# Attention edges of a two-layer graph network: four turns per loop iteration, logits' linear part in the relu columns, another order of the TensorE and ScalarE pieces

**Profiler page.** The page is one execution under the profiler, slowest core; times in us unless marked ns, Lnnn a source line. Parts: engine busy times, 40 slices in busy tenths (PEclk is TensorE's granted clock), DMA queues, the critical chain, the costliest instruction groups (busy, mean ns, idle before and its releaser), DMA issues. The chain is left out here.

```text
span 9374.4 us, 197765 instructions
## 1 busy us (share of the span) xinstructions
PE 7584.6 (81%) x48374; PEld 6171.1 (66%) x48374; DVE 7856.1 (84%) x18882; ACT 5089.8 (54%) x16555; POOL 5475.7 (58%) x5949
## 2 busy tenths in 40 slices
PE   4788888888888888888888847775688888888885
PEld 2677777777777777777777736663355555555555
DVE  3798898889888889889888865554599999999993
ACT  1455555555555555555555521111377777777771
POOL 0766666666666666666666337770277777777760
PEclk5899999999999999999999979995699999999995
DMA  1333333333333333333333236660233333333330
GB/s 69 94 92 90 89 90 90 90 89 92 90 89 91 90 90 90 90 89 91 89 90 90 67 116 181 181 181 17 51 91 89 89 89 89 88 89 89 89 79 17
DMA packets 738814, 856.42 MB, mean 91 GB/s; under 512 B 364096, under 2 KB 521408, under 8 KB 737856
## 3 DMA queue, kind: packets, MB, share of 16 engines
q0 software_dynamic: 241920, 413.20, 18.1%
q1 hardware_dynamic: 496576, 440.34, 15.7%
HBM read 704.54 MB, written 148.44 MB: 91 GB/s over the span
## 5 line engine op out<-in xcount | busy, mean ns | idle before, releaser
L475 POOL DMA_INDIRECT ae_gsrc<-tab_src,ae_idx x1616 | 1555.5, 963 | 1642.3 <-DVE ae_msg L574 871.9
L1137 POOL DMA_INDIRECT ce_node<-tab_conv,ce_idx x1808 | 1713.7, 948 | 1055.0 <-issue 631.5
L478 POOL DMA_INDIRECT ae_gdst<-tab_dst,ae_idx x1616 | 1559.7, 965 | 543.1 <-issue 542.8
L1227 PE MATMUL psum<-ce_prod,ce_plain 128*128 128x384 f32 x3616 | 1540.6, 508 | 337.9 <-DVE ce_prod L1200 275.2
L1212 ACT ACTIVATE ce_prod<-ce_raw,ce_y 128x64 f32<-128x64 f32 x5424 | 1466.4, 333 | 0.0
L619 PE MATMUL psum<-pack_sb,ae_first 128*128 128x128 f32 (+1 forms) x4848 | 848.2, 302 | 676.9 <-ACT ae_second_t L715 674.9
L619 PEld LDWEIGHTS psum<-pack_sb,ae_first 128*128 128x128 f32 (+1 forms) x4848 | 584.8, 150 | 871.0 <-ACT ae_second_t L715 851.5
L1210 ACT ACTIVATE ce_prod<-ce_raw,ce_y 128x160 f32<-128x160 f32 x1808 | 754.2, 417 | 527.7 <-DVE ce_raw L1159 527.7
L1229 PEld LDWEIGHTS psum<-ce_prod,ce_plain 128*128 128x128 f32 x3616 | 688.1, 190 | 480.0 <-issue 2.3
L636 PE MATMUL psum<-pack_sb,ae_first_t 128*128 128x196 f32 x3232 | 882.2, 355 | 3.1 <-ACT ae_first_t L711 2.0
L1227 PEld LDWEIGHTS psum<-ce_prod,ce_plain 128*128 128x128 f32 x3616 | 547.2, 191 | 484.7 <-DVE ce_plain L1188 343.0
(11 more groups left out here) (177 smaller groups left out, 19905.5 us busy)
## 6 DMA issues: line engine op xcount, KB each, us to landing
ag_val<-h_dram SPq DMA_DIRECT2D x452, 320.0 KB, 3.2
h_dram<-ae_hout SPq DMA_DIRECT2D x404, 320.0 KB, 2.8
ce_query<-in_query SPq DMA_DIRECT2D x452, 128.0 KB
ae_rin<-in_rin SPq DMA_DIRECT2D x404, 128.0 KB
ce_node<-tab_conv,ce_idx POOLq DMA_INDIRECT x1808
ae_gsrc<-tab_src,ae_idx POOLq DMA_INDIRECT x1616
ae_gdst<-tab_dst,ae_idx POOLq DMA_INDIRECT x1616
nodes<-in_x SPq DMA_DIRECT2D x2, 3920.0 KB, 13.8
```

What stands on the lines that cost most here:

```text
L475: pool.indirect_dma_start(gsrc[t.slot4][:, k, :], None, g["tab_src"], bass.IndirectOffsetOnAxis(ap=idx[t.pair][:, t.odd, k:k + 1], axis=0))\
L478: pool.indirect_dma_start(gdst[t.slot4][:, k, :], None, g["tab_dst"], bass.IndirectOffsetOnAxis(ap=idx[t.pair][:, t.odd, 4 + k:5 + k], axi ...
L1137: pool.indirect_dma_start(node[t.slot8][:, k, :], None, g["tab_conv"], bass.IndirectOffsetOnAxis(ap=idx[t.slot8][:, k:k + 1], axis=0))\
L1227: pe.matmul(b_a[t.slot], plain[t.slot4][:, k, :], prod[t.slot][:, k, 96:480], start=(k == 0), stop=False, skip_group_check=True)
```

**Starting point.**

- median of 3 runs: 9368.78 us
- the profiled execution's own time: 9376.17 us
- its span in the trace: 9374.4 us
- mean granted TensorE clock: 0.917
- busy share of the span: PE / VectorE / ScalarE / GpSimd: 81% / 84% / 54% / 58%
- DMA: 91 GB/s mean

**Reference program.**

```python
msg_s = (s_n @ Ws_src)[src] + (s_n @ Ws_dst)[dst]
msg_v = einsum('ncx,cd->ndx', v_n, Wv_src)[src] + einsum('ncx,cd->ndx', v_n, Wv_dst)[dst]
w1 = rbf @ W_rbf
m1_s, m1_v = _cg_tp(msg_s, msg_v, y0, y1, ...w1 in five parts...)   # products, dot and cross with y1
a = (m1_s @ W_alpha).reshape(e, H, AS_)              # H = 4 heads of AS_ = 16
a = where(a > 0, a, 0.2 * a)
a = sum(a * alpha_dot, axis=-1, keepdims=True)       # the logit of an edge and head
...segment softmax of a over dst gives alpha...
val_s = m1_s @ Ws_val
val_v = einsum('ecx,cd->edx', m1_v, Wv_val) * sigmoid(val_s @ Wg)[..., None]
m2_s, m2_v = _cg_tp(sigmoid(val_s), val_v, y0, y1, ...)
h = concatenate([m2_s @ Ws_vlin, einsum('ecx,cd->edx', m2_v, Wv_vlin)])
agg = segment_sum(alpha * h, dst)
```

**Change tried.**

- `loop` takes a size; the attention edges use four turns per iteration, all other loops stay at eight. The loads of indices and of y become one per turn (y twice, `y_early` and `y_late`), since the slots now go round by four.
- The linear part of a logit moves: its output column stands twice among the relu columns, once with plus and once with minus (0.25 and -0.25 times a column scaled by 0.8), as x = relu(x) - relu(-x). Each head has 18 columns, 72 in all, in place of 64 relu columns and 4 linear ones. VectorE's addition into `alpha` goes away; ScalarE copies the finished logit to `alpha`.
- The sum of four terms for the last columns of `second` (`diag`, 4 x 32 columns) becomes a sum of three terms into `dot` and, later, an addition of `bent`, the fourth. `yy` is read from a small tile that ScalarE copies each turn.
- TensorE: `turn` b=1 now stands behind the first half of `values_of`, `turn2` b=1 ahead of the second half of `maps`. ScalarE: `keep1` b=1 stands behind the first `keep_values`, and the second `keep_maps` is last in the body, behind the scaling and `keep2` b=2.

The core of the diff (left out: declarations of the new tiles and semaphores, the column renumbering in VectorE's first operations, the load of the indices, and the host's layout of weights):

```diff
@@ -63,31 +63,31 @@
 
 
 
-    def __init__(self, n, eighth, slot8):
-        self.n, self.eighth, self.slot8 = n, eighth, slot8
-        self.quarter, self.slot4 = 2 * eighth + slot8 // 4, slot8 % 4
-        self.half, self.slot = 4 * eighth + slot8 // 2, slot8 % 2
-        self.pair, self.odd = slot8 // 2, slot8 % 2
+    def __init__(self, n, turn, place, size):
+        self.n, self.turn, self.place, self.size = n, turn, place, size
+        self.quarter, self.slot4 = turn * (size // 4) + place // 4, place % 4
+        self.half, self.slot = turn * (size // 2) + place // 2, place % 2
+        self.eighth, self.slot8 = turn, place
 
     def __add__(self, d):
-        return At(self.n + d, self.eighth + (self.slot8 + d) // 8, (self.slot8 + d) % 8)
+        return At(self.n + d, self.turn + (self.place + d) // self.size, (self.place + d) % self.size, self.size)
...
     def inside(self, count):
         return not isinstance(self.n, int) or 0 <= self.n < count
 
 
-def loop(eng, body, first, last, count):
+def loop(eng, body, first, last, count, size=8):
 
 
     lo = 8
-    hi = (count - 8) // 8 * 8
+    hi = (count - 8) // size * size
     for m in range(first, lo):
-        body(At(m, m // 8, m % 8))
-    with eng.Fori(lo // 8, hi // 8) as i:
-        for u in range(8):
-            body(At(8 * i + u, i, u))
+        body(At(m, m // size, m % size, size))
+    with eng.Fori(lo // size, hi // size) as i:
+        for u in range(size):
+            body(At(size * i + u, i, u, size))
     for m in range(hi, last):
-        body(At(m, m // 8, m % 8))
+        body(At(m, m // size, m % size, size))
 
 
 def wait(eng, sem, value):
-                link(dve.tensor_scalar(w("m1_0")[:, 160:164], dots[:, :], 0.25, None, ALU.mult))
+                for at, const in ((AS, 0.25), (AS + 1, -0.25)):
+                    ins = dve.tensor_scalar(heads[:, :, at], dots[:, :], const, None, ALU.mult)
+                link(ins)
...
@@ -554,18 +564,20 @@
                         dve.wait_ge(dot_done, last(t.n + 3, 1))
                         for d, out in enumerate((diag[:, :, 0:3, :], plus[:, :, :, :], minus)):
                             dve.tensor_tensor(out, here[:, :, 0:6:2, :], cyclic(yb, d), ALU.mult)
-                        dve.tensor_tensor(diag[:, :, 3, :], here[:, :, 6, :],
-                                          g["yy"][:, bass.ds(4 * t.n, 4)].unsqueeze(2).to_broadcast([P, 4, CV]), ALU.mult)\
-                            .then_inc(outer2_done, 1)
+                        dve.wait_ge(yy_kept, t.n + 1)
+                        wait(dve, bent_done, t.n)
+                        dve.tensor_tensor(bent[:, :, :], here[:, :, 6, :], yy[t.slot][:, :].unsqueeze(2).to_broadcast([P, 4, CV]),
+                                          ALU.mult).then_inc(outer2_done, 1)
...
+                        dve.wait_ge(first_done, last(t.n + 3, 1))
                         dve.tensor_tensor(gated[t.slot4][:, :, 9:12:2, :], plus[:, :, 0:2, :], minus[:, :, 1:3, :],
                                           ALU.subtract)
                         dve.tensor_tensor(rest[:, :, 0:CV], plus[:, :, 2, :], minus[:, :, 0, :], ALU.subtract)
-                        dve.tensor_reduce(rest[:, :, 224:256], diag[:, :, :, :].rearrange("p k x c -> p k c x"), AX, ALU.add)\
-                            .then_inc(rest_done, 1)
+                        dve.tensor_reduce(dot[:, :, :], diag[:, :, :, :].rearrange("p k x c -> p k c x"), AX, ALU.add).then_inc(rest_done, 1)
                     t = m + -4
...
@@ -593,8 +605,10 @@
                     t = m + -2
                     if t.inside(SUPER):
                         wait(dve, logit_done, t.n)
-                        dve.tensor_tensor(scored[:, :, :], mapped[t.slot][:, :, 0:CS], adot.unsqueeze(1).to_broadcast([P, 4, CS]),
+                        dve.tensor_tensor(scored[:, :, :], mapped[t.slot][:, :, 0:72], adot.unsqueeze(1).to_broadcast([P, 4, 72]),
                                           ALU.mult).then_inc(scored_done, 1)
+                        dve.wait_ge(rest_done, t.n + 1)
+                        dve.tensor_tensor(second[t.slot][:, :, 224:256], dot[:, :, :], bent[:, :, :], ALU.add).then_inc(bent_done, 1)
                     t = m + -4
                     if t.inside(SUPER):
...
                     if t.inside(SUPER):
                         dve.wait_ge(scored_done, t.n + 1)
-                        wait(dve, alpha_done, t.n)
-                        dve.tensor_reduce(logit[:, :], scored[:, :, :].rearrange("p k (h a) -> p (k h) a", a=AS), AX, ALU.add)\
+                        wait(dve, logit_kept, t.n - 1)
+                        dve.tensor_reduce(logit[t.slot][:, :], scored[:, :, :].rearrange("p k (h a) -> p (k h) a", a=18), AX, ALU.add)\
                             .then_inc(logit_done, 1)
-                        dve.wait_ge(logit_done, t.n + 1)
-                        dve.tensor_tensor(g["alpha"][:, bass.ds(4 * t.n, 4), :], mapped[t.slot][:, :, CS:68],
-                                          logit[:, :].rearrange("p (k h) -> p k h", h=H), ALU.add).then_inc(alpha_done, 1)
-                loop(dve, body, -1, SUPER + 4, SUPER)
+                loop(dve, body, -1, SUPER + 4, SUPER, 4)
...
@@ -633,9 +644,9 @@
                     wait(pe, mapped_kept, 2 * t.n + half)
                     for i in range(2):
                         e = slice(P * (2 * half + i), P * (2 * half + i) + P)
-                        pe.matmul(b_m[:, i, 0:196], first_t[0][:, e], w("m1_0"), start=True, stop=False)
-                        pe.matmul(b_m[:, i, 196:292], first_t[1][:, e], w("m1_1"), start=False, stop=False)
-                        ins = pe.matmul(b_m[:, i, 164:260], first_t[2][0:V3, e], w("m1_2"), start=False, stop=True)
+                        pe.matmul(b_m[:, i, 0:200], first_t[0][:, e], w("m1_0"), start=True, stop=False)
+                        pe.matmul(b_m[:, i, 200:296], first_t[1][:, e], w("m1_1"), start=False, stop=False)
+                        ins = pe.matmul(b_m[:, i, 168:264], first_t[2][0:V3, e], w("m1_2"), start=False, stop=True)
                     ins.then_inc(pe_mapped, 1)
 
                 def values_of(t, half):
@@ -652,15 +663,16 @@
                     t = m + -1
                     if t.inside(SUPER):
                         pe.wait_ge(first_done, t.n + 1)
-                        for b in range(2):
-                            wait(pe, kept2, 3 * t.n - 7 + b)
-                            turn(t, b)
+                        wait(pe, kept2, 3 * t.n - 7)
+                        turn(t, 0)
                     t = m + -4
                     if t.inside(SUPER):
                         pe.wait_ge(kept2, 3 * t.n + 3)
                         values_of(t, 0)
                     t = m + -1
                     if t.inside(SUPER):
+                        wait(pe, kept2, 3 * t.n - 6)
+                        turn(t, 1)
                         pe.wait_ge(kept, 3 * t.n + 1)
                         turn(t, 2)
                     t = m + -4
...
@@ -672,7 +684,7 @@
                         maps(t, 0)
                     t = m + -3
                     if t.inside(SUPER):
-                        pe.wait_ge(rest_done, t.n + 1)
+                        pe.wait_ge(bent_done, t.n + 1)
                         pe.wait_ge(scaled, t.n + 1)
                         pe.wait_ge(kept, last(3 * t.n + 8, 3))
                         turn2(t, 0)
@@ -681,19 +693,21 @@
                         pe.wait_ge(spread, t.n + 1)
                         wait(pe, first_done, t.n)
                         for k in (0, 2, 1, 3):
-                            q, e = 64 * t.slot + 32 * (k // 2), P * (k % 2)
-                            ins = pe.matmul(b_w[:, k, :], rbfy_both[q:q + 32, e:e + P], w("wy")[q:q + 32, :], start=True, stop=True)
+                            q, e = 32 * (k // 2), P * (k % 2)
+                            ins = pe.matmul(b_w[:, k, :], rbfy[t.slot][q:q + 32, e:e + P], w("wy")[q:q + 32, :], start=True, stop=True)
                         ins.then_inc(pe_weights, 1)
+                    t = m + -3
+                    if t.inside(SUPER):
+                        pe.wait_ge(kept, last(3 * t.n + 9, 3))
+                        turn2(t, 1)
                     t = m + -1
                     if t.inside(SUPER):
                         maps(t, 1)
                     t = m + -3
                     if t.inside(SUPER):
-                        pe.wait_ge(kept, last(3 * t.n + 9, 3))
-                        turn2(t, 1)
                         pe.wait_ge(kept2, 3 * t.n + 1)
                         turn2(t, 2)
-                loop(pe, body, -1, SUPER + 4, SUPER)
+                loop(pe, body, -1, SUPER + 4, SUPER, 4)
 
             @block.scalar
             def _(act):
@@ -701,9 +715,9 @@
 
                     ks = slice(2 * half, 2 * half + 2)
                     act.wait_ge(pe_mapped, 2 * t.n + half + 1)
```

(91 more changed lines are left out.)

30 lines of the change are left out of this document (16 added, 14 removed), and 2 rows, old and new, of the table PACK.

**Estimate beforehand.** It took VectorE, and TensorE with ScalarE, to bound the attention edges near 12.62 us a turn; a fall to about 11.3 us gave 404 x 1.3 = 525 us less, so 8850 us expected, range 8700 to 9120.

**After the run.** The kernel now needs 7.6% less time.

| | before | after |
|---|---|---|
| median | 9369.51 us (4 runs) | 8655.19 us (4 runs, 8654.05 to 8659.35) |
| the profiled execution's own time | 9376.17 us | 8654.65 us |
| span in the trace | 9374.4 us | 8652.9 us |
| mean granted TensorE clock | 0.917 | 0.943 |

The changed kernel is faster: 714 us less, ratio 0.9239 with a 95% interval of 0.9225 to 0.9252. The range of the prediction ended at 8700 us.

A forecast was written before the change was run, and what follows sets the result against it.

The forecast's parts named there:

- the fall of VectorE's work: Attention edges: VectorE's own work per turn was to go from about 11.7 us to about 11.1.
- 0.2 us a turn set aside for TensorE: Attention edges: TensorE was to need about 11 us against VectorE's 11.1, and a turn about 11.3 us together.
- two chains: Attention edges: VectorE, and TensorE with ScalarE, were each said to be close to the 12.62 us turn.
- VectorE's 0.39 us of waiting: Attention edges: VectorE's wait per turn for ScalarE's copy of the maps, 0.39 us.
- the stall per iteration: Start of VectorE's edge loop: 4.0 us per iteration, 0.49 us a turn, taken as instruction fetch; four turns should remove it.
- The terms I gave: VectorE per turn: alpha addition 0.4 us and reduction 0.45 less; 128-column addition at most 0.28 and wider columns 0.07 more.
- the two chains together: Attention edges: with VectorE at about 11.1 us and TensorE about 11, a turn goes from 12.62 to about 11.3 us.
- The strongest way to a slower time: Edge loop: 4.0 us stall every four turns, later maps copy delaying VectorE over 0.6 us; about 9500 us, slower 0.07.

**Why the prediction was right in direction and short in size.**

The main cause first. Before the change, TensorE and ScalarE waited for each other in a ring of 12.1 us a turn, or 13.4 in the turns where TensorE's granted clock was 0.87, 12.6 in the mean; VectorE, at about 11.6 us of its own work, ran beneath it. The new order opens the ring, and then VectorE's shortened work, 10.84 us, is what a turn takes. VectorE's shorter work needs the new order: without it, the changed kernel took 9536.1 us, and 9400.3 with one small ScalarE copy moved out of the ring, both slower than the 9369.5 of before. The new order is worth something without the shorter work: the kernel before with it and four turns per iteration, but VectorE's old operations, took 9033.2. All together took 8655.2. The forecast was 8850 us, with 8700 as the lower end. What failed is the size of two terms: the fall of VectorE's work, taken as 0.6 us a turn and measured as 0.8, and 0.2 us a turn set aside for TensorE, which cost nothing.

1. *That two chains bound the kernel, VectorE and TensorE with ScalarE, both near 12.6 us a turn: half right.* The weight was wrong. VectorE's 0.39 us of waiting and its 0.49 us of stall per turn were read as parts of one VectorE chain, with two gains to collect. They were two forms of the same slack. This did not enter the forecast of the time, which started from VectorE's work without either; so it did no harm to the number. With four turns per iteration alone the stall fell from 4.0 us to 0.5 and the kernel gained 17 us; VectorE's wait for the maps grew to 0.6 us a turn in its place. What gave it away, and was in the trace before: ScalarE's scaling came every 12.1 or 13.4 us whether VectorE had just stalled or not.

2. *That the stall per iteration goes with a shorter loop body, as in the convolution loop: right; its worth of 0.49 us a turn was not.* Counted in the traces from branch to branch, waits included, VectorE's loop body had 386 instructions before and has 199 now; the convolution's, which does not stall with eight turns in it, has 213. The changed kernel with eight turns again (385 instructions) stalls once in each iteration, for 2.3 us, and takes 8810.5 us. So the loop size is worth 155 us in the changed kernel and 17 in the old one.

   The Trainium skill, page "Runtime: NRT & Kernel Launch", section "Instruction fetch mechanics", says that an engine other than TensorE buffers instructions in blocks of 256, two of them, filled in sequence, and that a taken branch to a target outside the two has to fetch it first. The traces fit this: the two kernels with bodies of 386 and 385 instructions, which can reach into a third block, stalled at the start of each iteration and moved five packets of 8 KB on the instruction queue per iteration (177 packets in 35 iterations, 200 in 40), and those with bodies of 201 (four turns alone) and 199 moved hardly any (none, and 3 in 3600 us). That the stall is this fetch is not shown by itself: the trace does not say which engine the packets were for, and ScalarE's bodies of 273 and 305 instructions in the same two kernels went on 0.19 and 0.25 us after their branch.

3. *That VectorE's work falls by 0.6 us, from 11.7 to about 11.1: short by a quarter of a microsecond, the first of the two mis-sized terms.* The terms I gave, 0.4 and 0.45 us less and 0.28 and 0.07 more, add to 0.50 and not to 0.6, so 0.1 us stood in the sum without a source, by luck on the right side. The work fell by 0.8, from 11.62 us (mean of nine turns in which it did not wait) to 10.84. By the starts of successive instructions: the addition into `alpha` with the drain ahead of it was worth 0.49 us, not 0.4 (the reduction into `logit` and the addition took 0.54 + 0.31 to the next start, the reduction alone now 0.36). Replacing the sum of four terms by a sum of three and an addition was worth 0.25, not 0.17 (0.96 against 0.50 + 0.20); with the sum of four terms put back alone the kernel took 8768.2 us, 113 more, 0.28 a turn. The three small copies of y and the product beside the first of them lost 0.08 us that I had not foreseen, and the wider product of the logits took 0.03 more. I had charged the new addition its busy time of 0.28 us and credited the removed work likewise, where only the distance to the next start counts: VectorE's operations overlap by some 0.08 us, and one that waits for the result just ahead of it costs more than its busy time.

4. *That the two chains together give 11.3 us: the second mis-sized term.* I had added 0.2 us because TensorE seemed to need about 11 us, close behind. That 11 came from the filled time of before, 10.8 us, which holds the turns at a lower clock: TensorE is busy 10.2 us in a turn at full clock and 11.7 at 0.87. In the changed kernel the clock in this stretch is 1.00, TensorE is busy 9.87 us a turn (3276.92 us for 332 turns), and VectorE never waits. The allowance had nothing to pay for.

5. *The sum.* Forecast 404 x 1.3 = 525 us less, measured 714: 0.26 us a turn from point 3 and 0.2 from point 4 are 404 x 0.46 = 186 us of the 189. The measured time lies 45 us below the range. The direction and the way it came about, VectorE's work setting the time once the order lets TensorE fill its gaps, were right; the sizes were not.

6. *The strongest way to a slower time, the stall kept and the gate held up by the later copy of the maps: neither happened.* No wait of VectorE for the maps is left in the changed kernel between 1000 and 4600 us.

The 714 us as the runs split them (rounded; the kernel between the last two shares was run once), in this sequence: 17 for the loop size, 320 for the order, 378 for VectorE's shorter operations, 113 of these for the sum of four terms, found by putting it back in the changed kernel. In another sequence the shares differ, as the runs in the old order show, where VectorE's shorter work was worth nothing. How much of the rest is due to the logits was read from the starts of instructions only; no kernel with the old logits alone was run.

**What to carry to other kernels.**

To see which chain bounds a software pipeline, cut the trace at the start of one fixed instruction of each engine and look at the turn lengths: the engine, or pair of engines, whose turns stay regular through the stalls of another sets the pace, and idle time on the other engines is slack, under whatever name it is listed. Price VectorE work by the distance from start to start, not by the busy time. And take an engine's floor from turns at one granted clock, since the mean over mixed turns overstates what it needs once its gaps are closed.

**What the runs showed of the hardware.**

- The granted TensorE clock fell in some turns and not in others of the same kernel. In the old order, where TensorE stands twice a turn (0.49 and 1.20 us before the first two transpose pieces), 3 turns of 8 had 0.87 (a mean of 2.4 GHz and, for about a quarter of the turn, 1.2 GHz) and the stretch 0.95; with ScalarE's copy of `yy` in the ring it was 175 turns of 276, and 0.92. In the changed kernel, where TensorE is busy 91% of the stretch and its longest wait is 0.8 us, it was 1.00 throughout. With eight turns per iteration, where TensorE stands up to 3.2 us once in each, it was 0.97. With the new order but VectorE's longer work, where TensorE stands up to 2.1 us, it was 0.93 over the stretch, and there it cost nothing that can be seen, since VectorE set the time. A small delay in a ring through TensorE can so cost more than itself: 0.23 us of copy cost 136 us, 0.34 us a turn, of which all but 0.09 us came with the larger share of turns at the lower clock. Which property of the gaps decides was not tried.
- VectorE's addition into `alpha`, whose address comes from the loop counter and which is two instructions in the trace, a register operation and the addition, held the next operation for 0.31 us at a busy time of 0.18, and for 0.72 us in the last turn of an iteration of four. On ScalarE, which has idle time, the same store is a copy, and no wait of VectorE for it is left in the changed kernel.
- A sum over four terms of 32 columns took 1038 ns and one over three 586 ns, for 512 and 384 input columns: 1.8 times the time for 1.33 times the columns. The reductions of the logits, 256 and 288 input columns, took 411 and 448 ns, about 1.1 ns a column; the sum of three lies near that line and the sum of four far above it. The two sums also write to different tiles, which no run told apart.
